# Delta-rule kernel: the substitution of the 16x16 blocks issued in the next turn's first part, in three pieces

### What is the reference?

```python
xn = _layernorm(x, axis=-1)                       # x: (8, 512, 256)
s = _L0_attn_ref(xn, ...)                         # gated delta rule, 16 heads of 64
g = _silu(_L0_ffn_ref(xn, ...))                   # two local-attention + MLP layers
return x + s * g

def step(S, inp):                                 # the delta rule, token by token
    qt, kt, vt, at, bt = inp
    ot = einsum('bhd,bhde->bhe', qt, S)
    ot = ot + D_param * sum(qt * kt) * vt
    kS = einsum('bhd,bhde->bhe', kt, S)
    S_new = at * (S - bt * kt[..., :, None] * kS[..., None, :]) + bt * kt[..., :, None] * vt[..., None, :]
    return (S_new, ot)
```

### Which lines change?

The substitution of a group leaves the tail of the turn that made it and is issued in `tiles` of the next turn: the steps inside the 4x4 blocks in chunk 0, the joins to 8x8 in chunk 1, the join to 16x16 in chunk 2, each between the scaling of the keys and the mask of the decay. The SyncE queue issues the way back of the inverses at the start of that turn. The scratch row `qkp` gets a buffer of its own, because `pb` is now live across `dot_qk`.

```diff
-    qkp = pb[:, 0:GW]
+    qkp = sb("qkp", [P, GW])[:, :]
...
         def turn(b, step):                      # SyncE
             now, mid, sub, conv, load = (group(b, step + k) for k in range(5))
+            if mid:
+                inverse_back(mid[0])
             if sub:
                 inverse_io(sub[0], sub[1] % 2)
...
-            if sub:
-                inverse_back(sub[0])
...
                 V.tensor_reduce(grid(TB, t, 0, (4 * DIAG, 4), (1, t)), pv, AX.X, ALU.add, negate=True).then_inc(tbs, 1)
+        def substitute_mid(i):
             join(i, 4)
...
-        def tiles(made, now):
+        def tiles(made, mid, now):              # VectorE
             for c in range(NT):
                 if now:
                     solve_rhs(*now, c)
                 if made:
                     scale_keys(*made, c)
+                if mid and c == 0:
+                    substitute(mid[0])
+                if mid and c == 1:
+                    substitute_mid(mid[0])
+                if mid and c == 2:
+                    substitute_end(mid[0])
+                if made:
                     mask_decay(*made, c)
...
-        def tail(conv, sub, mid, now):
+        def tail(conv, mid, now):
...
                 merge16_mid(mid[0])
-            if sub:
-                substitute(sub[0])
             if mid:
                 merge16_end(mid[0])
...
                 output_end(done(now))
-            if sub:
-                substitute_end(sub[0])
             if mid:
                 merge32_end(mid[0])
```

More of the change, by code:

```diff
@@ L1786, in turn @@
             now, mid, made, conv = (group(b, step + k) for k in range(4))
-            tiles(made, now)
-            tail(conv, made, mid, now)
+            tiles(made, mid, now)
+            tail(conv, mid, now)
         dve.wait_ge(init1, 1 + 5)
```

### What did one profiled run look like?

How to read it: one execution, slowest core, us unless ns; L and a number is a source line. 1 busy time by engine, 2 the same in 40 slices (tenths; PEclk the granted TensorE clock), 3 DMA queues, 4 the chain that set the end, 5 groups by cost and what they waited for, 6 DMA issues and landing times.

```text
span 4177.5 us, 88915 instructions
## 1 busy us (share of the span) xinstructions
PE 3670.4 (88%) x31336; PEld 2385.0 (57%) x31336; DVE 2875.0 (69%) x6250; ACT 1865.4 (45%) x3972; POOL 1585.7 (38%) x1422
## 2 busy tenths in 40 slices
PE   5999999999999999947888888888898888888976
PEld 3555555555555555525665656665666666656665
DVE  3565666665656566648887787887877878878751
ACT  2444444443444444434554554554545545545431
POOL 2111111111111111125565655565656656656542
PEclk9999999999999999968999999999999999999976
DMA  2000000000000000021111111111112121111110
GB/s 108 1 16 1 17 1 16 1 16 1 16 1 14 3 1 16 1 81 28 26 36 28 39 35 40 21 35 39 33 21 49 26 49 21 33 42 33 21 41 6
DMA packets 299139, 105.72 MB, mean 25 GB/s; under 512 B 273264, under 2 KB 286832, under 8 KB 297840
## 3 DMA queue, kind: packets, MB, share of 16 engines
q1 hardware_dynamic: 298624, 99.24, 10.1%
HBM read 73.78 MB, written 25.95 MB: 24 GB/s over the span
## 4 chain that ended last, share of the span: by engine, by line
PE 27%; DVE 14%; issue 6%; ACT 4%; DMA 2%; POOL 2%; SPq 1%; DVEq 0%; POOLq 0%; ACTq 0%
DVE d_acc L1522 5%; PE d_ps L2052 3%; PE d_ps L1858 3%; PE d_ps L1932 3%; PE d_ps L2037 3%; PE d_ps L2071 3%; PE d_ps L1894 2%; PE d_ps L1911 1%; PE d_ps L1903 1%; DMA blocks_scratch<-d_LT 1%; DVE d_AT L1571 1%; DVE d_pw L1625 1%; PE d_ps L1873 1%; DMA d_LB<-blocks_scratch 1%; POOL d_qk L1159 1%
## 5 line engine op out<-in xcount | busy, mean ns | idle before, releaser
L231 POOL TENSOR_TENSOR f_qk<-f_m 128x512 f32<-128x512 f32 x128 | 162.3, 1273 | 1393.2 <-DVE f_m L416 1393.2
L1522 DVE SCALAR_TENSOR_TENSOR d_acc<-d_ps,d_cw,d_acc 128x511 f32<-128x511 f32 (+2 forms) x576 | 423.9, 743 | 51.7 <-ACT d_acc L1292 38.1
L1858 PE MATMUL d_ps<-d_xnT,d_wqkv 128*128 128x512 f32 x768 | 415.1, 668 | 10.0 <-DVE d_acc L1522 10.0
L316 ACT ACTIVATE f_pr<-f_sm,f_nb,f_qsc 128x256 f32<-128x256 f32 (+1 forms) x512 | 289.2, 566 | 160.9 <-DVE f_nb L453 159.0
L715 PE MATMUL f_ps<-f_m,f_w 128*128 128x512 f32 (+1 forms) x768 | 338.0, 594 | 14.5 <-DVE f_m L497 14.5
L447 DVE CUSTOM_DVE_ANT_0 f_sm<-f_ps,f_mask 128x256 f32<-128x256 f32 (+1 forms) x512 | 179.8, 387 | 135.0 <-PE f_ps L621 129.1
L1164 POOL TENSOR_TENSOR d_rn<-d_ss,d_mhalf 128x8 f32<-128x8 f32 x128 | 220.9, 1726 | 132.5 <-DVE d_ss L1543 130.0
L1159 POOL TENSOR_TENSOR d_qk<-d_m 128x512 f32<-128x512 f32 x128 | 162.1, 1266 | 276.2 <-DVE d_m L1533 268.8
L715 PEld LDWEIGHTS f_ps<-f_m,f_w 128*128 128x128 f32 (+1 forms) x768 | 134.1, 178 | 214.7 <-issue 210.9
L1327 ACT ACTIVATE d_m<-d_qk 128x512 f32<-128x512 f32 x128 | 80.4, 628 | 394.7 <-POOL d_qk L1159 394.7
L646 PE MATMUL f_ps<-f_v,f_pT 128*128 128x64 f32 x1792 | 237.1, 273 | 19.4 <-DVE f_pT L461 19.4
(11 more groups left out here) (211 smaller groups left out, 8775.7 us busy)
## 6 DMA issues: line engine op xcount, KB each, us to landing
d_wqkv<-in_dwqkv SPq DMA_DIRECT2D x33, 768.0 KB, 4.5
blocks_scratch<-d_LT SPq DMA_DIRECT2D x128, 64.0 KB, 2.1
d_T<-inverse_scratch SPq DMA_DIRECT2D x128, 64.0 KB, 2.2
f_xin<-in_x SPq DMA_DIRECT2D x9, 512.0 KB, 4.3
d_xnT<-xnT_scratch SPq DMA_DIRECT2D x9, 512.0 KB, 6.4
xnT_scratch<-f_xT SPq DMA_DIRECT2D x8, 512.0 KB, 3.4
gate_scratch<-f_gate SPq DMA_DIRECT2D x8, 512.0 KB, 2.9
d_xnG<-xnT_scratch SPq DMA_DIRECT2D x8, 512.0 KB, 5.3
```

The source lines that it names most:

```text
L316: nc.scalar.activation(pr[:, u % AHEAD, j, k0:], sm[:, u % AHEAD, j, k0:], ACT.Exp, bias=nb[:, u % AHEAD, j:j + 1], scale=qsc[:, 0, w, h:h ...
L1522: V.scalar_tensor_tensor(out=a[:, k:], in0=ps[:, CV_BANK[n], 0:T - k], scalar=cw[:, X, s * CT + t, TAPS - 1 - k:TAPS - k], in1=a[:, k:], o ...
L1858: last = mm(ps[:, CV_BANK[n], :], wqkv[:, X, k, t * P:(t + 1) * P], xnT[:, k, :], start=k == 0, stop=k == KC - 1)
```

### How long did it take before?

| quantity | value |
|---|---|
| time, median of 3 (range) | 4184.48 us (4175.69 to 4196.33) |
| profiled execution's own time | 4179.32 us |
| its span | 4177.5 us |
| granted TensorE clock, mean | 0.945 |
| PE busy | 3670.4 us, 88% |
| DVE busy | 2875.0 us, 69% |
| ACT busy | 1865.4 us, 45% |
| POOL busy | 1585.7 us, 38% |

### What happened to the run time?

New time over old: 1.0301, so slower.

The changed kernel took 4312.25 us (4309.14 to 4317.09) against 4187.07 us before: a ratio of 1.0301, 95% interval 1.0273 to 1.0330, so 3.0% slower. The profiled execution's span is 4312.4 us, 134.9 us more than the 4177.5 us of before, and its granted clock is 0.913 after 0.945.

What follows compares the result with a forecast made beforehand. The prediction saw a loop where VectorE and TensorE wait for each other almost everywhere: +128 us in the first parts, -8 us in tails with output and -98 us in the others gave +22 us, near 4205 us, range 4145 to 4258 us.

Steps and rivals of the forecast that it cites:

- slower as the likeliest side: Whole kernel: slower by over 0.5% had chance 0.44, within 0.5% 0.25, faster by over 0.5% 0.31.
- The first part grows by about 4.0 us in each turn: First part, chunks 1 and 2: joins exceed VectorE's idle time by 1.4 and 2.6 us in 32 turns, +128 us.
- The first piece, counted as free: Chunk 0 of the first part: the few small steps inside the 4x4 blocks add no time.
- 2.1 us was read from one turn: Chunk 1: the joins to 8x8 take 2.1 us, less 0.7 us idle time, so 1.4 us more per turn.
- The third took 3.5 us, as counted: Chunk 2: the join to 16x16 takes 3.5 us, less 0.9 us idle time, so 2.6 us more per turn.
- the clock could come back in the tail: Tail: shorter TensorE idle time keeps the clock up, ordinary tails give back 6 us or more, -144 us, total 4160 us.
- 4.1 us back in each of 24 ordinary tails: Tails without output: TensorE's 2.09 us idle time goes, plus an estimated 2 us from the earlier chain, -98 us.
- 1 us was counted: Tails of the 8 turns with output: VectorE already waited 1.41 us for TensorE, so 1 us back each, -8 us.
- The way back of the inverses is hidden: Between chunk 2 and the tail: the inverses' return, which must now arrive there, costs no time.

### Why was the prediction wrong?

The prediction was 4205 us, range 4145 to 4258 us, with slower as the likeliest side; the time was 4312.25 us. The side was right and the size was not.

**The main cause.** VectorE's substitution was moved from the tail, where most of it stood in slack, into the first part of the turn, where VectorE and TensorE wait for each other and little is idle: the move used 85.1 of the 93.6 us that VectorE had waited there for the decay, and the rest of the work lengthened the turn. With the substitution left out, the kernel with the old order took 4146.19 us and the one with the new order 4143.66 us; with it, 4187.07 and 4312.25 us. The same work costs about 39 us in the tail and about 170 us between key scaling and decay mask. The moved transfers and the separate buffer alone gave 4187.20 us, no difference.

**"The first part grows by about 4.0 us in each turn", +128 us: right in its mechanism, too small.** The substitution lengthened the first parts of 29 whole turns by 151.3 us, 5.2 us each; this is the changed kernel against the one with the new order and no substitution. Against the kernel before, a first part without the long low clock went from about 32 to 36.8 us, 4.9 us. Two rows of the kernel before, the wait before the mask of chunk 0 and a product of the second piece in an ordinary tail:

```profile
3072.02 0.69 DVE L1559 TENSOR_TENSOR d_em<-d_ex,d_mshift 128x508 f32<-128x508 f32 x1 [1.58 <-ACT d_ex L1334]
3043.72 2.10 DVE L1625 TENSOR_TENSOR d_pw<-d_TB,d_pb 128x64 f32<-128x64 f32 x1
```

The first piece, counted as free, took 2.2 us (median), of which 1.58 us found idle time. The second took 3.15 us on average where 2.1 us was read from one turn: a single undisturbed instance was taken for the mean. Its 64-element product took 0.23 us in the turn that was read, 2.1 us in 16 turns of the kernel before, and up to 1.1 us in the changed kernel. The third took 3.5 us, as counted. By these lengths the three would add 0.6 + 2.4 + 2.6 = 5.6 us a turn, an estimate. The 4.9 us hold some low clock too, 6.8 us of half clock behind the late VectorE, and how much of them that makes was not separated.

**The clock was put on the wrong side only: this step failed too.** The prediction saw that the clock could come back in the tail, and gave that as the way to a faster kernel; it had no term for a clock lost in the first part. The clock did come back in the 14 tails with neither output nor gates (0.97 on average after 0.93), but the first parts lost it. 8 of 29 took about 42.9 us at a clock of 0.72, others 36.8 us at 0.86: some 8 x 6 = 48 us. The late pieces are not what makes these eight: with the new order and the substitution left out there were eight as well, of 37 to 38 us, and the first parts summed to 970.6 us after 929.8, about 41 us more. TensorE's work in the tail takes part in them: with its idle time there filled by extra matmuls, two first parts over 41 us were left of eight, and the sum fell from 1121.9 to 1081.1 us. Whether the idle time or the later start did it was not separated.

The late pieces have a low clock of their own. In chunks with a late VectorE, TensorE idles up to 2.8 us, with the third piece moved alone 3.0 us, and the decay sum behind the wait takes 2.07 instead of 1.10 us. With the third piece moved alone the clock was 1.00 ahead of a wait of 3.02 us and 0.53 behind it. The Trainium skill, "TensorE: Matmul & The Clock Gate", section "HAM oscillation — how this bites in real kernels", tells of a kernel in which each wait for data between groups of matmuls lets the clock fall, so that each next group starts at half rate. The traces agree at this place; in the tail a wait of 2.45 us was followed by a lower clock in one turn and by the full clock in the next.

**"4.1 us back in each of 24 ordinary tails", -98 us of -106: this step failed.** The tails gave back 50.1 us. In the 14 tails with neither output nor gates among the first 28 they went from 33.7 to 30.1 us, 3.6 us, near what was counted. The 7 tails that also compute the gates went from 37.0 to 37.9 us. There VectorE had already waited 1.7 to 2.9 us for TensorE in front of the merge subtraction, as it had in the turns with output (1.4 us), and without the pieces it only waits longer, about 4.9 us. The view of the waits had said so: before the change VectorE waited at that place in 15 of 32 turns. The prediction used one turn for 24. The tails with output gave 0.6 us, where 1 us was counted.

**The sum.** Predicted +128 - 106 = +22 us; measured in the profiled runs, over 29 of the 32 turns, +192 in the first parts and -50 in the tails, and -6 in the last turns: +135 us with the rounding and the start. The 113 us between them are 56 us that the tails did not give back, about 41 us of low clock in the first parts that had no term, and 23 us by which the pieces cost more than 128 us, less the 7 us of the last turns and the start.

**"The way back of the inverses is hidden": right**, as the kernel with only that part of the change shows (ratio 1.0001).

**Not settled.** Why the low clock comes in one first part and not in the next, with the same instructions (36.9 us and then 42.8 us), was not isolated. TensorE in two successive tails of the changed kernel, behind the same wait of 2.45 us:

```profile
3046.90 0.74 PE L1962 MATMUL d_ps<-d_Y,d_R 32*32 32x32 f32 x64 [2.45 <-DVE d_Y L1644]
3047.57 3.21 PE L1861 MATMUL d_ps<-d_xnT,d_wqkv 128*128 128x512 f32 x4
...
3114.64 0.74 PE L1962 MATMUL d_ps<-d_Y,d_R 32*32 32x32 f32 x64 [2.45 <-DVE d_Y L1644]
3115.32 1.98 PE L1861 MATMUL d_ps<-d_xnT,d_wqkv 128*128 128x512 f32 x4
```

The first of the two tails ran at 0.94 and the first part behind it took 36.9 us; the second kept the full clock, and the first part behind it took 42.8 us. The extra matmuls in the tail show only that TensorE's work there takes part. A run with the first two pieces moved alone was not made.

### What carries over to other kernels?

Before moving work to "idle" slots, add up the idle time of that slot in every kind of turn and compare it with the work's mean length, not that of one clean instance. Do the same for what the old place gives back: where the engine already waits behind the work, taking the work out only lengthens the wait. Then look at what the other engine does during the overhang: here TensorE's wait of about 3 us was paid again as slower matmuls behind it. Leaving the work out in both places, with all waits kept, prices the two places, and also shows which part of a loss is there without the work.

### What did the runs show of the hardware that was not expected?

One and the same VectorE product (128x512, two inputs in SBUF) took 1.01 to 1.03 us in 24 of the changed kernel's 32 turns and 1.87 us in 7. GpSimd in a slow case, beside the product from 3160.75 to 3162.62 us:

```profile
3159.75 0.80 POOL L1173 TENSOR_TENSOR d_qg<-d_qk,d_coef 128x256 f32<-128x256 f32 x1
3160.53 1.20 POOL L1148 TENSOR_TENSOR d_lm<-d_tri,d_la 128x512 f32<-128x512 f32 x1
3161.68 1.21 POOL L1188 TENSOR_TENSOR d_Sg<-d_St,d_gt 128x128 f32<-128x128 f32 x1
```

The last of them took 0.43 us in another chunk of the same turn, so both engines look slower where they meet. In a fast case GpSimd was idle when the product began, and the instruction that it began 0.35 us later took 1.57 us, where it took 1.04 us in a chunk without the product beside it:

```profile
3091.84 1.02 DVE L1620 TENSOR_TENSOR d_pw<-d_LB,d_TB 128x512 f32<-128x512 f32 x1
3092.19 1.57 POOL L1148 TENSOR_TENSOR d_lm<-d_tri,d_la 128x512 f32<-128x512 f32 x1 [0.55 <-ACT d_gt L1320]
```

The Trainium skill, "SBUF — State Buffer", section "Who interferes with whom", says that a VectorE instruction with two SBUF inputs contends with a GpSimd instruction that reads SBUF, since its second input comes through the interface that the two share. These rows agree; no run here takes GpSimd away.

The move of the third piece alone cost more (4364 us) than that of all three (4312 us). Both have first parts of the same sum, 1119.7 and 1121.9 us; the difference stands in the tails, 1088.3 and 1047.5 us. Why one piece lengthens the first parts as much as three is read from the traces and was not tested apart. Moved alone it took 4.0 us instead of 3.5 us, since its first product took about 1.87 us in 26 of 32 turns instead of 7. And in the changed kernel TensorE runs parts of the chunks at half clock while VectorE is late anyway, so that the slow stretch and the late VectorE may partly hide each other.
